# The first eight steps of x projected with 32-bit operands, and the launch reordered

**Trace summary.** The page is one execution under the profiler, slowest core; times in us unless marked ns, Lnnn a source line. Parts: engine busy times, 40 slices in busy tenths (PEclk is TensorE's granted clock), DMA queues, the critical chain, the costliest instruction groups (busy, mean ns, idle before and its releaser), DMA issues.

```text
span 938.2 us, 55624 instructions
## 1 busy us (share of the span) xinstructions
PE 905.3 (96%) x23959; PEld 863.2 (92%) x23959; DVE 884.7 (94%) x2372; ACT 681.1 (73%) x1669; POOL 363.1 (39%) x504
## 2 busy tenths in 40 slices
PE   5899999999999999999999999999999999999787
PEld 2689999999999999999999999999999999999774
DVE  7989999999999999999999999999999999999997
ACT  4958777777777777777777777777777777766653
POOL 0014444434434444443443444344344444433331
PEclk9999999999999999999999999999999999999999
DMA  9201111111011011101101110111000000000000
GB/s 341 75 25 32 43 32 33 31 37 33 26 38 32 28 37 32 37 26 38 32 26 37 32 35 29 37 32 31 21 21 26 27 15 26 27 20 20 26 15 14
DMA packets 29333, 35.83 MB, mean 38 GB/s; under 512 B 3616, under 2 KB 27936, under 8 KB 28960
## 3 DMA queue, kind: packets, MB, share of 16 engines
q1 hardware_dynamic: 29088, 32.27, 10.6%
HBM read 23.87 MB, written 8.39 MB: 34 GB/s over the span
## 4 chain that ended last, share of the span: by engine, by line
PE 88%; DVE 7%; issue 2%; ACT 2%; DMA 1%; SPq 0%; DVEq 0%; ACTq 0%
PE ps_rk L350 36%; PE ps_gi L404 25%; PE ps_rz L350 18%; PE ps_n L350 9%; DVE wih_lo L759 1%; DMA gi<-wih_in 1%; DVE q L759 1%; PE ps_gi L413 1%; DVE ps_own L805 1%; ACT ps_act L633 0%; ACT th_hi L637 0%; DVE ps_own L762 0%; DVE whh_lo L759 0%; DVE ps_own L759 0%; ACT gi L576 0%
## 5 line engine op out<-in xcount | busy, mean ns | idle before, releaser
L633 ACT ACTIVATE ps_act<-q 128x256 f32<-128x256 f32 x256 | 98.9, 386 | 157.4 <-DVE q L759 156.1
L404 PE MATMUL ps_gi<-xs_hi,wih_hi 128*128 128x256 f16 x720 | 196.3, 273 | 0.3 <-ACT gi L576 0.3
L404 PE MATMUL ps_gi<-xs_hi,wih_lo 128*128 128x256 f16 x720 | 196.2, 273 | 0.0
L404 PE MATMUL ps_gi<-xs_lo,wih_hi 128*128 128x256 f16 x720 | 196.2, 273 | 0.0
L350 PE MATMUL ps_rk<-th_hi,cpl_lo 128*128 128x64 f16 x4096 | 161.3, 193 | 13.7 <-ACT th_hi L637 12.8
L350 PEld LDWEIGHTS ps_rk<-th_hi,cpl_lo 128*128 128x128 f16 x4096 | 144.0, 98 | 20.2 <-issue 16.7
L350 PE MATMUL ps_rk<-th_lo,cpl_hi 128*128 128x64 f16 x4096 | 161.4, 193 | 0.0
L350 PE MATMUL ps_rk<-th_hi,cpl_hi 128*128 128x64 f16 x4096 | 161.4, 193 | 0.0
L350 PEld LDWEIGHTS ps_rk<-th_hi,cpl_hi 128*128 128x128 f16 x4096 | 137.1, 98 | 0.0
L350 PEld LDWEIGHTS ps_rk<-th_lo,cpl_hi 128*128 128x128 f16 x4096 | 137.1, 98 | 0.0
L759 DVE SCALAR_TENSOR_TENSOR th_lo<-ps_act,th_hi 128x256 f16<-128x256 f32 x256 | 108.1, 422 | 23.3 <-ACT ps_act L641 22.9
(11 more groups left out here) (175 smaller groups left out, 2070.5 us busy)
## 6 DMA issues: line engine op xcount, KB each, us to landing
ring<-x_in SPq DMA_DIRECT2D x64, 128.0 KB, 2.3
out<-ring SPq DMA_DIRECT2D x64, 128.0 KB, 1.9
xs_raw<-x_in SPq DMA_DIRECT2D x60, 128.0 KB, 2.2
gi<-wih_in SPq DMA_DIRECT2D x4, 768.0 KB, 8.3
whh_raw<-whh_in SPq DMA_DIRECT2D x4, 768.0 KB, 11.5
cpl_raw<-cpl_in SPq DMA_DIRECT2D x1, 1024.0 KB, 15.6
q<-cond_in SPq DMA_DIRECT2D x1, 128.0 KB, 2.1
h<-cond_in SPq DMA_DIRECT2D x1, 128.0 KB, 8.6
```

What stands on the lines that cost most here:

```text
L404: last = nc.tensor.matmul(ps.rearrange("p (j b) -> p j b", j=CHUNK), w[:, k, m * P:(m + 1) * P], v[:, :, k, :], start=(r == 0), stop=(r == ...
L633: nc.scalar.activation(th, q[:, s, :], ACT.Tanh).then_inc(th_ready, 1)
```

**Timings so far.**

- median of 3 runs: 940.34 us (939.28 to 940.71)
- profiled execution: 939.98 us, span 938.2 us
- TensorE matmul busy: 905.3 us, 96%, 23959 instructions
- VectorE busy: 884.7 us, 94%
- ScalarE busy: 681.1 us, 73%
- GpSimd busy: 363.1 us, 39%
- chain that ended last: TensorE 88%, VectorE 7%, ScalarE 2%, DMA 1%

**Task.**

```python
gi = x @ W_ih + b_ih;  gh = h @ W_hh + b_hh
r = sigmoid(i_r + h_r); z = sigmoid(i_z + h_z); n = tanh(i_n + r * h_n)
h = (1 - z) * n + z * h
...
dq = q - q**3 / 3 - p + drive + tanh(q) @ coupling.T + bias      # in each of 4 stages
dp = EPSILON * (q + ALPHA - BETA * p)
...
x = x + h_of_each_step          # drive of the second part
x = x + q_of_each_step
```

**Modification.** The first two chunks of x (eight time steps, 24 pieces) are no longer split: TensorE multiplies raw x by raw wih, both in 32 bits, one matmul of 128x256 in place of three, four of them a piece. The raw wih gets a buffer of its own (it lay in gi before), and eight of the pieces begin as each block of wih lands. The first chunk goes into six whole PSUM banks, zeroed by TensorE, and VectorE stores two pieces at a time with the bias alone. The two halves of wih are now made later: hi of blocks 0 and 1 in the launch, the rest of hi at the launch's end and in step 0, lo in the launch (block 0) and in steps 0 to 2 (the other blocks). The sizes of wih and of the initial state are reduced over the partitions by GpSimd. Of the second chunk, two pieces come ahead of the first gates, three behind them, one in step 0, and three each, also in 32 bits, in steps 1 and 2. The scales of whh and cpl are made earlier in VectorE's order, and the drive of step 0 is prepared ahead.

```diff
-        half_rz = [ps_rz[:, 0:KB], ps_rz[:, KB:2 * KB]]
-        start_places = [ps_rk[0][:, 0:KB], ps_rk[1][:, 0:KB], ps_gi[0][:, 0:KB], ps_gi[1][:, 0:KB]] + half_rz + [ps_n[:, 0:KB]]
-        start_places = start_places + start_places[0:4] + start_places[0:1]
-        FIRST_ROUND = 7
+        size_sums = ps_rk[1][:, 300:300 + T // CHUNK]
+
+        first_banks = [ps_rk[0], ps_rk[1], ps_gi[0], ps_gi[1], ps_act, ps_own]
...
         def piece_place(g):
-            return start_places[g] if g < M3 else ps_gi[g % PIECES][:, 0:KB]
+            if g < M3:
+                return first_banks[g // 2][:, g % 2 * KB:(g % 2 + 1) * KB]
+            return ps_gi[g % PIECES][:, 0:KB]
...
-                raw = gi[k // 2][:, :, :, :].rearrange("p m j b -> p (m j b)")
-                sp.dma_start(raw[:, k % 2 * 1536:(k % 2 + 1) * 1536], wih_in[:, k, :]).then_inc(wih_loaded[k], 16)
+                sp.dma_start(raw_wih(k), wih_in[:, k, :]).then_inc(wih_loaded[k], 16)
...
+            def raw_piece(g, k, start):
+
+                m = g % M3
+                v = ring[:, :, k * B:(k + 1) * B] if g < M3 else xs_raw[:, 0:CHUNK, k * B:(k + 1) * B]
+                mm = nc.tensor.matmul(piece_place(g).rearrange("p (j b) -> p j b", j=CHUNK),
+                                      raw_wih(k)[:, m * P:(m + 1) * P], v, start=start, stop=(k == K - 1),
+                                      skip_group_check=(g < M3))
                 if k == K - 1:
-                    mm.then_inc(size_summed, 1)
-                keep_busy(ps_gi[0][:, :], zeros, 6)
-
-            def first_round(k, part):
-                if part == 0:
-                    pe.wait_ge(wih_hi_ready, k + 1)
-                if part == 2:
-                    pe.wait_ge(wih_lo_ready, k + 1)
-                w, v = (wih_lo if part == 2 else wih_hi), (xs_lo[0] if part == 1 else xs_hi[0])
-                for m in range(FIRST_ROUND):
-                    in_rz = 4 <= m < 6
-                    last = nc.tensor.matmul(start_places[m].rearrange("p (j b) -> p j b", j=CHUNK),
-                                            w[:, k, m * P:(m + 1) * P], v[:, :, k, :],
-                                            start=(k == 0 and part == 0 and not in_rz), stop=(k == K - 1 and part == 2),
-                                            skip_group_check=in_rz)
-                    if k == K - 1 and part == 2:
-                        last.then_inc(gi_summed, 1)
-
-            def second_round(m):
-                for k in range(K):
-                    for part in range(3):
-                        w, v = (wih_lo if part == 2 else wih_hi), (xs_lo[0] if part == 1 else xs_hi[0])
-                        last = nc.tensor.matmul(start_places[m].rearrange("p (j b) -> p j b", j=CHUNK),
-                                                w[:, k, m * P:(m + 1) * P], v[:, :, k, :],
-                                                start=(k == 0 and part == 0), stop=(k == K - 1 and part == 2))
-                last.then_inc(gi_summed, 1)
+                    mm.then_inc(gi_summed, 1)
+
+            def raw_pieces(first, lo, hi):
+
+                for n in range(lo, hi):
+                    i, k = divmod(n, K)
+                    if k == 0:
+                        if first + i < M3 + PIECES:
+                            pe.wait_ge(gi_first_ready, 4)
+                        else:
+                            pe.wait_ge(gi_ready, stored_pieces(first + i - PIECES + 1))
+                    raw_piece(first + i, k, k == 0)
...
-            pe.wait_ge(xs_hi_ready, CHUNK)
-            first_round(0, 0)
-            pe.wait_ge(xs_lo_ready, CHUNK)
-            first_round(0, 1)
-            first_round(1, 0)
-            first_round(1, 1)
-            first_round(0, 2)
...
-            second_round(11)
+            for u in range(CHUNK):
+                pe.wait_ge(x_loaded[u], 16)
+            for k in range(K):
+                pe.wait_ge(wih_loaded[k], 16)
+                for g in range(2 * K):
+                    raw_piece(g, k, False)
+            for g in range(2 * K, M3):
+                for k in range(K):
+                    raw_piece(g, k, False)
+            for u in range(CHUNK, 2 * CHUNK):
+                pe.wait_ge(xs_loaded[x_slot(u)], 16)
+            raw_pieces(M3, 0, 2 * K)
...
-            pe.wait_ge(gi_ready, 7)
-            keep_busy(ps_gi[0][:, :], whh_hi[:, 0, 0:512], 16)
-            gates_rz(1, 0, 64)
+            raw_pieces(M3 + 2, 0, 3 * K)
             pe.wait_ge(cpl_lo_ready, K)
...
                 if t == 0:
-                    gates_rz(1, 64)
+                    gates_rz(1)
                     gates_n(1)
-                    pe.wait_ge(xs_hi_ready, 2 * CHUNK)
-                    pe.wait_ge(xs_lo_ready, 2 * CHUNK)
-                    project(M3, 0, 2 * 3 * K)
-                if more_pieces:
-                    pe.wait_ge(xs_hi_ready, CHUNK * ((first + 2) // M3 + 1))
-                    pe.wait_ge(xs_lo_ready, CHUNK * ((first + 2) // M3 + 1))
+                if more_pieces and first < RAW_PIECES:
+                    raw_pieces(first, 0, 6)
+                elif more_pieces:
+                    pe.wait_ge(wih_lo_ready, 2 * K)
+                    pe.wait_ge(xs_hi_ready, CHUNK * ((first + 2) // M3 + 1 - RAW_CHUNKS))
+                    pe.wait_ge(xs_lo_ready, CHUNK * ((first + 2) // M3 + 1 - RAW_CHUNKS))
                     project(first, 0, 18)
                 coupling(t, 1)
                 stay_warm(t, 1)
                 if t == 0:
-                    project(M3 + 2, 0, 4 * 3 * K)
-                if more_pieces:
+                    raw_pieces(M3 + 5, 0, K)
+                if more_pieces and first < RAW_PIECES:
+                    raw_pieces(first, 6, 12)
+                elif more_pieces:
                     project(first, 18, 36)
...
+            size_wih(1)
+            size_wih(3)
+            size_whh(1)
+            act.wait_ge(wih_scaling, 4)
+            split_wih_hi(0)
+            size_whh(3)
+            split_wih_hi(1)
+            act.wait_ge(whh_scaling, 3)
+            split_whh_hi(0)
+            split_whh_hi(1)
...
-            act.wait_ge(consts_ready, 2)
+            store_gi(M3)
+            store_gi(M3 + 1)
+            act.wait_ge(cpl_scaling, 3)
+            split_cpl_hi(0)
+            split_cpl_hi(1)
+            split_cpl_hi(2)
             act.wait_ge(half_ready, 1)
             gate_rz(0)
+            split_cpl_hi(3)
+            gate_n(0)
             seed_rz(1)
+            seed_n(1)
+            store_gi(M3 + 2)
+            split_h_hi(0)
+            keep_b(0)
             act.wait_ge(cpl_scaling, 4)
-            split_cpl_hi(0)
-            gate_n(0)
-            seed_n(1)
-            split_cpl_hi(1)
-            split_cpl_hi(2)
-            split_h_hi(0)
-            split_cpl_hi(3)
-            keep_b(0)
             seed_e1(0)
             scale_e1(0)
+            store_gi(M3 + 3)
+            split_wih_hi(2)
+            store_gi(M3 + 4)
...
                 if t == 0:
-                    store_gi(M3 + 4)
+                    store_gi(M3 + 5)
+                    split_wih_hi(3)
                 if more_pieces:
...
+            largest(mags[:, MAG_WIH:MAG_WIH + 1], wih_mags[:, :], mags_ready)
+            dve.wait_ge(allmags_ready, 1)
+            floor_of(MAG_COND, 1.0, wih_scaling)
+            floor_of(MAG_WIH, 2.0 ** -60, wih_scaling)
+            power_of(MAG_WIH, MAG_COND + 1, wih_scaling, 2)
+            scale_of(MAG_WIH, MAG_COND + 1, wih_scaling, 3)
+            size_whh(0)
+            size_whh(2)
+            split_wih_lo(0, 0)
+            split_wih_lo(0, 1)
...
+            def store_first(i):
+
+                dve.wait_ge(gi_summed, 2 * i + 2)
                 dve.wait_ge(gi_bias_ready, 2)
-                dve.wait_ge(wih_lo_ready, K)
-                dve.wait_ge(x_scaling, 4)
-                nc.vector.tensor_scalar(gi[0][:, g, :, :].rearrange("p j b -> p (j b)"), piece_place(g), gi_unscale[:, 0:1],
-                                        gi_bias[:, g:g + 1], op0=ALU.mult, op1=ALU.add).then_inc(gi_first_ready, 1)
+                nc.vector.tensor_tensor(gi[0][:, 2 * i:2 * i + 2, :, :].rearrange("p m j b -> p m (j b)"),
+                                        first_banks[i][:, :].rearrange("p (m n) -> p m n", m=2),
+                                        gi_bias[:, 2 * i:2 * i + 2].unsqueeze(2).broadcast_to([P, 2, KB]),
+                                        ALU.add).then_inc(gi_first_ready, 1)
...
+                if t == 0:
+                    split_wih_lo(1, 0)
+                    split_wih_lo(1, 1)
+                elif t <= RAW_CHUNKS:
+                    split_wih_lo(t + 1, 0)
...
+                if 1 <= t <= RAW_CHUNKS:
+                    split_wih_lo(t + 1, 1)
```

More of the change, by code:

```diff
@@ L35 @@
 PIECES = 2
-MAG_WHH, MAG_COND, MAG_CPL = 0, 1, 2
+MAG_WIH, MAG_COND, MAG_WHH, MAG_CPL = 0, 1, 2, 3
 AHEAD = 9
@@ L55, in gru_rk4_kernel @@
     FIRST_PIECES = M3 + 6
-    BY_DVE = 4
+    FIRST_BANKS = M3 // 2
+    RAW_CHUNKS = 2
```

(141 more changed lines are left out.)

195 lines of the change are left out of this document (48 added, 147 removed).

**Outcome.** Run time stayed within half a per cent, down by 0.42%.

The changed kernel takes 935.92 us (median of 5 runs, 935.36 to 936.38) beside 939.55 us before (median of 5, 939.28 to 940.71): the ratio is 0.9958 with a 95% interval of 0.9947 to 0.9969, 3.6 us less. The profiled execution took 935.92 us, its span is 933.9 us.

The account below looks back on a forecast made before the run. The prediction took TensorE to set the pace and the launch to count by when it reaches the steady steps. About 5 us gained less 2.8 in steps 1 and 2 was put at about 2.5: 937.5 us, range 931 to 946.

Parts of the forecast that it names:

- the mechanism: Launch: raw projection starts at 9.2 us instead of 19.43, and VectorE and ScalarE drop half of the splitting there.
- The price of a 32-bit product: TensorE's raw products: one assumed to cost four 16-bit products of 0.11 us, 0.44 us, replacing three.
- The rival: 32-bit matmul's weight load not hidden, 0.6 us or more: 948 us; strongest way to slower, slower in all 0.26.
- The gain of the launch: Launch and step 0: one piece left instead of six, third coupling near 59 instead of 64.1, about 5 us gained.
- the 8 us to the first coupling: Before step 0: VectorE's whh_lo ends near 40, first coupling starts near 48, three raw pieces fit in between.
- That ScalarE and VectorE limit step 0 up to its third coupling: Step 0: third coupling near 59 us, limited by the chain through ScalarE and VectorE.
- The loss in steps 1 and 2: Steps 1 and 2: raw products 1.3 us more each, deferred wih_lo 1.8 us on VectorE; 1.3 to 1.5 us a step.

**Why the prediction was right, and which of its terms were off.**

The forecast was 937.5 us, 2.8 less than the 940.34 then known; measured are 935.92 beside 939.55, 3.6 less. The direction, the range (931 to 946) and the mechanism held. The forecast's sum has a slip: a gain of 5 us less a loss of 2.8 is 2.2 and not "about 2.5", and 937.5 takes off 2.8.

**The main cause.** The gain is the earlier start of TensorE's queue: raw wih is multiplied from 9.04 us on, where the split one could start only at 19.43. With this start alone held back until 17.72, by 37 more zero matmuls, the kernel lost all of the gain and more: step 0 ended 7.85 us later and the kernel took 943.7 us (one run, the kernel before beside it 940.67). In the changed kernel that step ends 8.68 us earlier than before the change, and the sum closes: it starts 10.39 us earlier, and from the first product to the end of step 0 it needs 1.71 us more, 52.03 us for 50.32. The two stretches, before and changed (stretch, length, busy us of PE, PEld, DVE, ACT, POOL, clock, DMA, GB/s):

```profile
19.43:69.75 50.32, 45.25 (x817) 39.56 (x818) 45.28 (x108) 37.61 (x63) 6.44 (x8) 1.00 0.23 81
9.04:61.07 52.03, 50.27 (x732) 44.94 (x731) 44.16 (x104) 36.09 (x55) 6.36 (x9) 1.00 0.38 145
```

TensorE is busy 5.02 us more in its stretch and idles 1.76 us instead of 5.07. The 5.02 us are 7.6 for the dearer products and 0.8 for their slow start (the first eight instructions took 2.71 us, eight later ones 1.89), less some 3.5 for useless matmuls that the kernel before ran between its first gates and its first coupling (its timeline of TensorE):

```profile
42.59 3.62 PE L413 MATMUL ps_gi<-whh_hi 128*128 128x512 f16 x16
```

Three raw pieces stand in their place now. So almost half of what the dearer products add went where nothing useful stood.

**The price of a 32-bit product** was assumed, at four 16-bit ones, 0.44 us. It is two instructions of 0.216 us, 0.432. Eighteen pieces of it until the end of step 0 cost 72 x 0.432 - 216 x 0.109 = 7.6 us more TensorE time than split ones; the change pays that with the earlier start. The rival, a product of 0.6 us or more with its weight load in the open, is refuted: the loads of 190 ns are hidden. Its 948 us is also less than its own terms give: 8 to 10 us and twice 2 us on top of 937.5 are 949.5 to 951.5, if nothing of them is absorbed.

**The gain of the launch was mis-sized**, 5 us forecast and 8.7 measured. The forecast let VectorE's last whh_lo end near 40 us, the first coupling start near 48 and the third of step 0 near 59. They came at 35.97, 44.82 and 55.23. VectorE's order in the new launch was guessed some 4 us too long up to whh_lo; TensorE's queue, not VectorE, ended the gates at 38.3 us. Behind the gates the forecast kept the 8 us to the first coupling that the kernel before took (42.6 to 50.55), and they became 6.5. With the drive of step 0 made behind the first cell again, TensorE's wait there grew from 0.92 to 1.70 us, so about half of these 1.5 us is the drive prepared ahead; the other half is not shown. That ScalarE and VectorE limit step 0 up to its third coupling held: the chain that ended last runs through them from 38.3 to 55.25 us.

**The loss in steps 1 and 2 was mis-sized too**, 2.6 to 3.0 us forecast, 3.55 measured. The two costs, TensorE's dearer products and VectorE's deferred splits, were rightly taken as running side by side, but VectorE's, the larger, was put at 1.8 us with 0.6 us spare. Its two half splits take 1.01 and 1.17 us, and the steps lengthen by 1.84 and 1.71. With those splits cut to 16 columns of 1536 step 1 fell from 15.57 to 15.11 us, TensorE's limit; with a quarter of the raw products left out instead it stayed at 15.58; with both it took 13.98.

**What stayed open.** The lead is 5.08 us at the end of step 3 and 4.27 at the end, lost in a few single steps, 0.1 to 0.2 us each. No run was aimed at that. Nor did any run keep the early start with the splits of wih put back into the launch, so how much VectorE's lighter load adds to the gain is not shown; with the products held back to 17.72 us, 0.83 us of it were left at the end of step 0.

The errors have opposite signs: 3.7 us too little gain, 0.6 to 0.9 too little loss, and the late 0.8 not foreseen. So the spans differ by 4.3 us and the medians by 3.6, where 2.2 were summed. That the forecast gain of 2.8 us lies within 1 us of the measured 3.6 is in part luck: a launch term 3.7 us too small was partly undone by the two losses.

**What to carry to other kernels.**

While one engine's queue runs without gaps, a dearer form of its work (here 4/3 of the time per product) pays if it can begin that much earlier: compare what it adds to the queue with the idle time ahead of the queue, and with the useless work in it, not with the same work elsewhere. Where deferred work loads two engines in the same steps, relief of one shows little (0.46 us and nothing in step 1 here, 1.59 for both); look at the second's busy time first. An issue order that puts the operand of the first product ahead, together with useless matmuls until it lands, took 934.13 us here beside 935.92; the matmuls alone took 935.08. The intervals of the ratio to before just overlap (0.9922 to 0.9949 with that issue order, 0.9947 to 0.9969 for the changed kernel). Two halves of the deferred split moved to better places made it 933.54 (0.9918 to 0.9943), which is just clear of the changed kernel's.

**What the runs showed of the hardware.**

TensorE's pace at the first real product depends on what it did before. Zero matmuls of 512 columns start 0.43 us apart at first and 0.216 apart later in the same row of them (the 10 from 4.80 us on in the changed kernel, behind a pause of 1.74 us, do not reach the quick pace before 9 us). The Trainium skill, "TensorE: Matmul & The Clock Gate", Part 1, says that the slow state is the default and activity releases it, which these rows bear out. With zeroing from 1.17 us until the landing, the first 16 instructions of raw products took 3.5 us. In the changed kernel, with that pause in its zeroing, they took 4.3. In a run whose zeroing ended early, behind an idle stretch of 3.9 us, they took 5.2 at granted clocks of 0.74 and 0.62. The length of the last idle stretch alone doesn't set it: behind one of 0.63 us, with the pause in the zeroing ahead of it, they took 5.5 (timeline of TensorE in the run with fewer raw products in steps 1 and 2):

```profile
10.04 3.75 PE L437 MATMUL ps_rk<-ring,wih_raw 128*128 128x256 f32 x8 [0.63 <-DMA wih_raw<-wih_in]
13.58 2.11 PE L437 MATMUL ps_gi<-ring,wih_raw 128*128 128x256 f32 x8
```

In the changed kernel's trace the granted clock reads 1.00 in the first 9 us although the matmuls go at half pace there, and so it does in that run from 10.0 to 13.6 us; the spacing is the safer sign.

wih's first transfer of 768 KB, issued at 3.04 us, was there between 7.7 and 9.9 us in eleven traces. In the run with 9.9 us, which left out products only behind step 0, that step ended at 63.28 us, in the changed kernel, with 7.7, at 61.07: 1.0 us of the difference is the later first product (10.04 for 9.04), 1.2 the slower 16 instructions. In the changed kernel it is the zeroing, up to 9.25 us, and not the landing that sets the start. Issued at 1.2 us the transfer was there at 5.8 to 5.9 us in three traces.
